# Score blocks of a cross-attention layer as three fp32r products of split operands

### What is the reference?

```python
x = x + tanh(g_xattn[0]) * _L0_xattn_ref(ctx_1024, ctx_1024, _layernorm(x), Wk, Wv, bv, Wq, bq, Wo, bo)
x = x + tanh(g_ffn[0])   * _L0_ffn_ref(_layernorm(x), router_w, expert_gate, expert_up, expert_down, ...)

def _L0_xattn_ref(k, v, q, Wk, Wv, bv, Wq, bq, Wo, bo):
    kp = einsum('bsd,ed->bse', k, Wk)
    vp = einsum('bsd,ed->bse', v, Wv) + bv
    qp = einsum('bsd,ed->bse', q, Wq) + bq
    scores = einsum('bqd,bkd->bqk', qp, kp) * scale
    probs = softmax(scores)
    ctx = einsum('bqk,bkd->bqd', probs, vp)
    return einsum('bqd,ed->bqe', ctx, Wo) + bo
```

### What does the change do?

From batch 1 on, eight of the 12 full score blocks of a batch are no longer one fp32 product, but three fp32r products that add up in PSUM: high part of the context with high part of the query, high with low, and low with high. ScalarE writes the high parts (`ctx_hi` in two halves of four blocks, `q_hi`), GpSimd subtracts them for the context's low part, DVE for the query's. The parts of batch b+1 are made during step b, in one set of buffers; the program of ScalarE for a step is reordered.

```diff
+            def split_context_low(b, par, h):          # GpSimd
+                cols = slice(h * PIECE * 128, (h + 1) * PIECE * 128)
+                wait(pool, "ctx_hi_ready", 2 * (b - 1) + h + 1)
+                settle(pool)
+                pool.tensor_tensor(ctx_lo[:, cols], ctx_raw[par][:, cols], ctx_hi[:, cols].bitcast(F32),
+                                   ALU.subtract).then_inc(S["ctx_lo_ready"], 1)
...
                 if has(-3):
                     keep_xn2_lo(b - 3)
+                if has(1):
+                    split_context_low(b + 1, 1 - par, 0)
+                    split_context_low(b + 1, 1 - par, 1)
                 if has(-4):
                     scatter(b - 4, par)
...
             def keep_query(b, par):
                 wait(act, "query_done", b + 1)
-                wait(act, "scores_done", PARTS * (b - 1))
+                if type(b) is not int or b > 0:
+                    keep_query_hi(b)
                 act.activation(q_t[par][:, :], ps_small, ACT.Identity, bias=c_qk[:, 0:1]).then_inc(S["q_ready"], 1)
+
+            def keep_query_hi(b):
+                wait(act, "scores_done", PARTS * (b - 1) + SPLIT // 2)
+                act.activation(q_hi[:, :], ps_small, ACT.Identity, bias=c_qk[:, 0:1]).then_inc(S["q_hi_ready"], 1)
+
+            def split_context_high(b, half, par, h):   # ScalarE
+                cols = slice(h * PIECE * 128, (h + 1) * PIECE * 128)
+                wait(act, ctx_t_in[par], 16 * half + 16)
+                wait(act, "scores_done", PARTS * (b - 1) + (h + 1) * PIECE // 2)
+                settle(act)
+                act.activation(ctx_hi[:, cols], ctx_raw[par][:, cols], ACT.Copy).then_inc(S["ctx_hi_ready"], 1)
...
                     divide_o(b - 2)
+                if has(1):
+                    split_context_high(b + 1, half + par, 1 - par, 0)
+                if has(-2):
+                    keep_o(b - 2)
+                if has(1):
+                    split_context_high(b + 1, half + par, 1 - par, 1)
+                    keep_xn_t(b + 1)
                 if has(-1):
                     exponential(b - 1, 1 - par, 2)
-                if has(-2):
-                    keep_o(b - 2)
-                if has(-1):
                     exponential(b - 1, 1 - par, 3)
-                if has(1):
-                    keep_xn_t(b + 1)
                 if has(-1):
                     exponential(b - 1, 1 - par, 4)
...
+            def keep_query_lo(b, par):                 # DVE, ahead of the statistics of b+3
+                wait(dve, "q_ready", b + 1)
+                wait(dve, "q_hi_ready", b)
+                wait(dve, "scores_done", PARTS * (b - 1) + SPLIT // 2)
+                settle(dve)
+                dve.tensor_tensor(q_lo[:, :], q_t[par][:, :], q_hi[:, :].bitcast(F32), ALU.subtract).then_inc(S["q_lo_ready"], 1)
...
-                last = pe.matmul(ps_s[:, c * T * 128:(c + 1) * T * 128], ctx_raw[par][:, c * 128:(c + 1) * 128], q_t[par][:, :],
-                                 start=True, stop=True)
+                if c < SPLIT and not starting(b):
+                    if c == 0:
+                        wait(pe, "q_hi_ready", b)
+                        wait(pe, "q_lo_ready", b)
+                    if c % PIECE == 0:
+                        wait(pe, "ctx_hi_ready", 2 * (b - 1) + c // PIECE + 1)
+                        wait(pe, "ctx_lo_ready", 2 * (b - 1) + c // PIECE + 1)
+                    pe.matmul(block, ctx_hi[:, cols], q_hi[:, :], start=True, stop=False)
+                    pe.matmul(block, ctx_hi[:, cols], q_lo[:, :], start=False, stop=False)
+                    last = pe.matmul(block, ctx_lo[:, cols], q_hi[:, :], start=False, stop=True)
+                else:
+                    last = pe.matmul(block, ctx_raw[par][:, cols], q_t[par][:, :], start=True, stop=True)
```

More of the change, by code:

```diff
@@ L27, in flamingo_layer @@
     PARTS = PAIRS + 1
+    SPLIT = 8
+    PIECE = SPLIT // 2
     STEPS = PAIRS + 2
@@ L74, in flamingo_layer @@
         y_token = probs_t_all[:, 0:NT * D].rearrange("p (n d) -> p n d", d=D)
+        ctx_hi = sb("ctx_hi", [128, SPLIT * 128], F32R)
+        ctx_lo = sb("ctx_lo", [128, SPLIT * 128], F32R)
+        q_hi = sb("q_hi", [128, T * 128], F32R)
+        q_lo = sb("q_lo", [128, T * 128], F32R)
         q_t = [sb(f"q_t{i}", [128, T * 128]) for i in range(2)]
@@ L185, in flamingo_layer @@
                  "scores_done tops_kept max_step max_turned neg_max_ready diag_ready spread_done less_max_ready less_done exp_done "
-                 "stats_part stats_ready veps_ready rstd_ready shift_part shift_ready xn_ready xt_done xt_ready "
+                 "stats_part stats_ready veps_ready rstd_ready shift_part shift_ready xn_ready xt_done xt_ready ctx_hi_ready ctx_lo_ready q_hi_ready q_lo_ready "
                  "query_done q_ready pv_done o_ready o_turned o_t_ready proj_done "
@@ L893, in step @@
                     dve.wait_ge(S["ld_x_rest"], 16)
+                if has(1):
+                    keep_query_lo(b + 1, 1 - par)
                 if has(3):
@@ L1135, in scores @@
                     wait(pe, "less_done", PARTS * (b - 1) + c // 2 + 2)
-                last = pe.matmul(ps_s[:, c * T * 128:(c + 1) * T * 128], ctx_raw[par][:, c * 128:(c + 1) * 128], q_t[par][:, :],
-                                 start=True, stop=True)
+                block = ps_s[:, c * T * 128:(c + 1) * T * 128]
+                cols = slice(c * 128, (c + 1) * 128)
+                if c < SPLIT and not starting(b):
[10 more added lines that the diff above has]
+                    last = pe.matmul(block, ctx_raw[par][:, cols], q_t[par][:, :], start=True, stop=True)
                 if c % 2 == 1:
```

### What does the profiler show before the change?

How to read it: one execution, slowest core, us unless ns; L and a number is a source line. 1 busy time by engine, 2 the same in 40 slices (tenths; PEclk the granted TensorE clock), 3 DMA queues, 4 the chain that set the end, 5 groups by cost and what they waited for, 6 DMA issues and landing times.

```text
span 345.7 us, 8798 instructions
## 1 busy us (share of the span) xinstructions
PE 330.5 (96%) x2320; PEld 295.6 (86%) x2321; DVE 255.2 (74%) x774; ACT 198.2 (57%) x512; POOL 172.1 (50%) x310
## 2 busy tenths in 40 slices
PE   5889999999999999999999999999897999999995
PEld 5778899998998999989989999988785888888784
DVE  2686877878889888888798787974584676666445
ACT  3354755867759658677586674576314555455320
POOL 7322042375665755756557524336730666666550
PEclk9999999999999999999999999999999999999998
DMA  6990614517347165173361551400422332232194
GB/s 194 303 304 10 189 38 159 183 70 237 105 134 227 42 201 170 66 235 94 142 215 54 174 150 57 113 0 23 147 78 54 86 94 83 85 91 63 47 326 160
DMA packets 45612, 44.98 MB, mean 130 GB/s; under 512 B 3088, under 2 KB 40096, under 8 KB 45584
## 3 DMA queue, kind: packets, MB, share of 16 engines
q1 hardware_dynamic: 43312, 39.97, 37.7%
q0 software_dynamic: 2272, 4.67, 4.1%
HBM read 36.87 MB, written 7.76 MB: 129 GB/s over the span
## 4 chain that ended last, share of the span: by engine, by line
PE 83%; DVE 5%; issue 3%; POOL 2%; DMA 2%; ACT 2%; SPq 1%; DVEq 0%; POOLq 0%; ACTq 0%
PE ps_o L1172 25%; PE ps_s L1136 23%; PE ps_s L1419 5%; PE ps_s L1391 3%; PE ps_s L1393 3%; PE ps_s L1392 3%; PE ps_s L1406 2%; PE ps_o L1186 2%; PE ps_q L1216 2%; PE ps_q L1149 2%; PE ps_q L1127 2%; PE ps_s L1222 2%; PE ps_s L1224 2%; PE ps_s L1223 2%; DVE probs_t_all L786 2%
## 5 line engine op out<-in xcount | busy, mean ns | idle before, releaser
L1172 PE MATMUL ps_o<-ctx_rows_all,probs_t_all 128*128 128x129 f32 (+1 forms) x832 | 100.3, 274 | 0.0
L1172 PEld LDWEIGHTS ps_o<-ctx_rows_all,probs_t_all 128*128 128x128 f32 (+1 forms) x832 | 98.1, 191 | 1.7
L1136 PE MATMUL ps_s<-q_t,ctx_raw 128*128 128x256 f32 x384 | 95.2, 380 | 1.2 <-ACT q_t L548 0.9
L1136 PEld LDWEIGHTS ps_s<-q_t,ctx_raw 128*128 128x128 f32 x384 | 68.3, 190 | 8.4 <-issue 1.5
L571 ACT ACTIVATE probs_t_all<-probs_t_all 128x512 f32<-128x512 f32 x96 | 59.2, 623 | 2.9 <-DVE probs_t_all L786 2.9
L786 DVE TENSOR_TENSOR probs_t_all<-ps_s,less_max 128x512 f32<-128x512 f32 x96 | 58.7, 677 | 0.0
L528 POOL DMA_INDIRECT token_y<-y_sorted,numbers x39 | 37.7, 967 | 33.8 <-DVE y_sorted L1070 18.3
L482 POOL DMA_INDIRECT sorted_x<-xs,row_new x32 | 32.8, 1026 | 40.1 <-DVE row_new L855 34.3
L756 DVE TENSOR_TENSOR tops<-ps_s,tops 128x512 f32<-128x512 f32 x64 | 43.9, 685 | 3.5 <-PE ps_s L1136 0.8
L582 ACT ACTIVATE spread_max<-ident,neg_max 128x128 fp32r<-128x128 f32 x32 | 11.1, 394 | 34.4 <-DVE neg_max L776 34.4
L718 ACT ACTIVATE ctx_raw<-ps_s 128x256 f32<-128x256 f32 x39 | 14.9, 383 | 27.2 <-PE ps_s L1393 27.2
(11 more groups left out here) (170 smaller groups left out, 648.4 us busy)
## 6 DMA issues: line engine op xcount, KB each, us to landing
ctx_raw<-ctx_t SPq DMA_DIRECT2D x16, 800.5 KB, 6.3
ctx_rows_all<-ctx_n SPq DMA_DIRECT2D x16, 768.0 KB
x_sorted<-sorted_x SPq DMA_DIRECT2D x39, 64.5 KB
w_raw<-expert_gu SPq DMA_DIRECT2D x8, 256.0 KB, 4.4
probs_t_all<-token_y SPq DMA_DIRECT2D x4, 512.0 KB, 5.9
out<-X SPq DMA_DIRECT2D x7, 256.0 KB, 3.0
X<-x SPq DMA_DIRECT2D x1, 1536.0 KB, 9.5
token_y<-y_sorted,numbers POOLq DMA_INDIRECT x39, 2.2
```

What stands on the lines that cost most here:

```text
L1136: last = pe.matmul(ps_s[:, c * T * 128:(c + 1) * T * 128], ctx_raw[par][:, c * 128:(c + 1) * 128], q_t[par][:, :], start=True, stop=True)
L1172: last = pe.matmul(ps_o[:, t * A:(t + 1) * A], probs_t[par][0:n, c, t, :], ctx_rows[par][0:n, c, :], start=(c == 0), stop=(c == KC - 1))
```

### How fast was the old version?

| what | value |
|---|---|
| time, median of 3 runs | 349.21 us (348.01 to 349.37) |
| the profiled execution's own time | 347.5 us |
| its span | 345.7 us |
| TensorE (PE) busy | 330.5 us, 96% |
| DVE busy | 255.2 us, 74% |
| ScalarE (ACT) busy | 198.2 us, 57% |
| GpSimd (POOL) busy | 172.1 us, 50% |
| score blocks, L1136 | 95.2 us busy in 384 records, 1.2 us idle before them |
| weighted sums, L1172 | 100.3 us busy in 832 records, no idle before them |

### What happened to the run time?

The kernel now needs 27.4% more time.

| | time, median | lowest to highest |
|---|---|---|
| before | 348.61 us (4 runs) | 347.75 to 349.37 |
| changed | 443.60 us (4 runs) | 441.77 to 447.21 |

The changed kernel takes 1.274 times as long (95% interval 1.270 to 1.279): 95.0 us more. The spans of the two profiled executions are 345.7 and 440.0 us, 94.3 us apart.

The account below looks back on a forecast made before the run. The prediction took TensorE's matmuls to bound the 13.9 us step before, and ScalarE's wait for the late context to hold up the projection after the change: 63 + 22 + 2 = 87 us on 349, so 436 us, between 408 and 460.

Parts of the forecast that it names:

- The projection starts 10.3 us into a step, not 5.1: In the step starting at 159.41, ScalarE's wait for the context moves TensorE's projection from 164.52 to about 169.7: 5.2 us lost.
- The last scores come 4.0 us behind the projection, not 2.2: Behind the projection, ScalarE's second split, xn_t, three exponentials and two query copies delay the last scores: 1.8 us more.
- Nine steps cost 7.0 us each, 63 in all: In nine attention steps, the late projection and the later last scores together lose 7.0 us a step, 63 us in the sum.
- Four steps without an expert's weights cost 5.4 each, 22 in all: In four steps without an expert's weights ahead of the context load, it is issued about a microsecond earlier: 5.4 us each.
- The step of batch 1 costs 2 us more: In the attention part, the step of batch 1 adds some 2 us to the sum.
- The lower clock: A lower granted clock after stalls, allowed for only in the upper part of the range up to 460 us.
- The cheaper blocks bring nothing, as they lie ahead of the wait: TensorE's cheaper score blocks, which could give back 6 to 8 us, lose their gain in the wait ahead of the projection.
- ScalarE, DVE and GpSimd all have room for the extra work: In each attention step, new work of 1.6 us on ScalarE, about 0.4 on DVE and 2.6 on GpSimd would fit.

### Why was the prediction right?

**The main cause.** In the middle of a step ScalarE was told to make the high part of the next batch's context before that context had landed (it stood 6.2 us for it in the step looked at), and to do so ahead of a copy (o_t) for which TensorE's output projection waits. TensorE stood idle ahead of the projection for 62.5 us in 13 steps. With the context load issued half a step earlier, and nothing else changed, the kernel took 364.2 us and not 443.6; with the loads left, and the splits moved to the end of ScalarE's step (the low parts on GpSimd later too), it took 364.3. Both take away 79 of the 95 us.

**The time.** Forecast 436 us, between 408 and 460; measured 443.6. The forecast named the cause and its place. It added up 87 us; the profiled executions are 94.3 us apart. Of its terms:

- *The projection starts 10.3 us into a step, not 5.1.* It took the issue and the landing of the context, one split and one copy from the trace of before. Measured: 10.55 in the step looked at, and between 8.9 and 11.5 over the 13 steps, 9.9 on average. Right, and on average 0.4 us too late.
- *The last scores come 4.0 us behind the projection, not 2.2, since ScalarE has seven things in a row to do behind the copy.* Measured: 3.95 (4.1 on average over the 13 steps). The number is right, the reason only partly. With TensorE kept busy by products of ones during the wait, so that its clock stayed at 1.00, it was 3.26 (3.2 on average). ScalarE's order thus explains 1.1 of the 1.8 us, and the lower granted clock, 0.62 in this stretch, the other 0.7; on average over the steps it is about half and half.
- *Nine steps cost 7.0 us each, 63 in all.* Measured by the distances from one step's last scores to the next, 187.8 us for nine against 13.86 each before: 63.1. That it agrees to 0.1 us is partly luck: single steps cost 6.1 to 8.9 us, the projection came 0.3 us earlier than forecast on average over these nine (10.0 us into the step), and the next step's first scores came 0.3 us later behind the last ones than before (6.8 and 6.57 us), which the forecast did not have.
- *Four steps without an expert's weights cost 5.4 each, 22 in all.* This is the term that was too small: 7.1, 7.7, 6.4 and 6.1, together 27.3 us. The forecast spoke of an issue about a microsecond earlier, but took 1.6 us off its 7.0. In these steps the context landed 8.0 to 9.5 us after the first scores, and the projection came 4.7 us later than before, not the 3.6 that the term leaves: 4.6 of the 5.7 us that are missing from four times 5.4. The last scores came 4.3 us behind the projection and not 4.0: the other 1.1 us.
- *The step of batch 1 costs 2 us more.* Measured: its last scores come at 30.9 us and not at 28.6, 2.3 us.
- *The lower clock.* It stood only in the range. It cost 13.4 us, by the run with the busy TensorE (430.2 us). It does not come on top of the terms above: most of it lies in the stretch behind the projection, which the forecast sized well and laid to ScalarE alone.
- *Behind the attention steps the sum had nothing.* From the last scores of all to the end it was 126.2 us, and 124.3 before: 1.9 us that no run explains.
- *The cheaper blocks bring nothing, as they lie ahead of the wait.* Right: with one fp32 product a block in place of the three, and all splits and waits kept, the time was 443.57 us, the same. The product's price was read rightly too: with the load early, 0.12 us each in the chain of waits, 0.36 a block against 0.43.
- *ScalarE, DVE and GpSimd all have room for the extra work.* This holds only on average, and it is a step of the forecast that failed, though it moved no number of the sum. Without the long wait the kernel still takes 15 us more than before. With the load early and the splits ahead of the query's copies, TensorE waits 11.0 us for q_t. With the load early and the splits behind the query's copies, that wait is 2.8 us, but a small DVE operation is held up beside GpSimd's low parts (1.26 us in place of 0.14), TensorE waits 9.0 us for DVE, and the time is the same (364.0 us). That the one wait leads to the other is read from the trace, not shown by a run.

Against 15 us of cost the three products bring little: with the load early they were 2.0 us faster than one fp32 product a block (364.2 and 366.2 us, intervals overlapping), of 8 us that 120 blocks could give. With the load early, the parts made as in the change and not used, the kernel took 366.2 us, 17 us more than before. So in each of the three better placements that were tried (364.0 to 364.3 us) the change loses by what its parts cost to make. Whether another distribution of the 4.6 us of splitting over the engines would do it was not tried.

### What carries over to other kernels?

Before work on the next tile is put into this tile's step, look up when that tile's load lands, counted from the start of the step, and which engine's next instruction in order stands behind the new wait; free time on an engine says nothing of when its input is there. A wait that an engine off the critical path takes on becomes TensorE's wait when anything TensorE needs is next in that engine's program. And price the idle time twice: for itself, and for the clock behind it.

### What did the runs show of the hardware?

- After 5.4 us without work TensorE ran at a granted clock of 0.62 on average for the next 4 us; 80 small bf16 products during the wait kept it at 1.00 and saved 13.4 us of 443.6 in 13 steps. In three other steps, with 4.7, 5.6 and 4.4 us of idle time, stretches of about 4 us around or behind its end had 0.50, 0.54 and 0.54.
- A DVE subtraction or product with both inputs in SBUF can be held up by GpSimd: with the load early and the splits late, a 128x16 product that takes 0.14 us alone took 1.25 us (median of 16) where GpSimd subtracted fp32 tiles of 128x512 from SBUF at the same time, and ended with GpSimd's last operation; with the loads late and the splits at the end of the step, the comparison behind it took 0.99 us (median) and not 0.17. The reduction of PSUM by DVE (`neg_max`) took 0.42 us beside the same GpSimd work, as before. The Trainium skill, "SBUF — State Buffer", section "SBUF: two separate sides", says that a GpSimd operation that reads SBUF and a DVE operation with two SBUF inputs lock each other out for a whole instruction. The traces agree for these large subtractions. Beside a GpSimd operation on 128x2 (`rstd`, 0.72 us in the trace, begun 0.14 us earlier) no such wait shows: in the kernel with the load early and the splits late, a DVE subtraction of 128x256 with both inputs in SBUF (`q_lo`) took 0.43 us beside it.
